# Second layer norm's factor from the first norm's moments in a fused attention and mixture-of-experts kernel

## The edit

The first norm's moments now give both factors. With v the variance of the mixed rows, the first is (v + eps)^-1/2; the second is that of the rows times that of the rows after it, ((1 + eps) v + eps^2)^-1/2, and it is applied to the mixed rows and their mean, not to the normalised rows. Two logarithms and one exponential over both make the factors, in the place where the first factor was made. The normalised rows are still written, and no longer measured.

```diff
+        eps_sq_col = sb("eps_sq_col", [P, 1])
...
+            def both_inverse_stds(b):
+
+                a.wait_ge(aggregated[0], b + 1)
+                a.activation(log_var[:, 0, :], mean_var[:, 0, :, 1], ACT.Ln, bias=eps_col[:, 0:1])
+                a.activation(log_var[:, 1, :], mean_var[:, 0, :, 1], ACT.Ln, bias=eps_sq_col[:, 0:1], scale=1.0 + EPS).then_inc(logged[0], 1)
+                a.wait_ge(logged[0], b + 1)
+                a.activation(rstd[:, 0:2, :], log_var[:, 0:2, :], ACT.Exp, scale=-0.5).then_inc(rstd_done[0], 1)
+
...
             feature_exp(Body(-2, False))
-            inverse_std(0, 0)
+            both_inverse_stds(0)
             feature_exp(Body(-1, True))
-            inverse_std(1, 0)
...
-            inverse_std(0, 1)
-            inverse_std(1, 1)
+            both_inverse_stds(1)
...
                         bias_qk(body, 2)
-                    if g == 3 and body.front:
-                        inverse_std(1, body.i + 2)
...
                     if g == 2 and body.front:
-                        inverse_std(0, body.i + 2)
+                        both_inverse_stds(body.i + 2)
...
+            v.memset(eps_sq_col[:], EPS * EPS)
...
             def normalise(n, t, dst, src):
-                return v.tensor_scalar(dst, src, mean_var[:, n, t, 0:1], rstd[:, n, t:t + 1], ALU.subtract, ALU.mult)
+                return v.tensor_scalar(dst, src, mean_var[:, 0, t, 0:1], rstd[:, n, t:t + 1], ALU.subtract, ALU.mult)
...
-            def moments_x1(b):
-                apart(v, setup_vec, (x1_done, b + 1))
-                moments(1, b, [x1_all[:, bass.ds(b * TB + t, 1), :] for t in range(TB)])
-
             def second_norm(body):
                 b = body.i + 2
-                v.wait_ge(rstd_done[1], b + 1)
+                v.wait_ge(rstd_done[0], b + 1)
                 at_least(v, a_filled, body.after("normed"))
                 for t in range(TB):
-                    last = normalise(1, t, normed[:, t:t + 1, :], x1_all[:, bass.ds(b * TB + t, 1), :])
+                    last = normalise(1, t, normed[:, t:t + 1, :], mixed[:, t:t + 1, :])
...
                 first_norm(b)
-                moments_x1(b)
-                aggregate(1, b)
                 second_norm(body)
...
                     if g == 3:
-                        if body.front:
-                            aggregate(1, i + 2)
                         if body.prev:
                             aggregate(2, i - 1)
...
                             add_attention(body)
-                        if body.front:
-                            moments_x1(i + 2)
                         if body.prev:
                             moments_hidden(body)
```

## What the kernel has to compute

```python
def _layernorm(x, axis=-1, eps=1e-05):
    m = jnp.mean(x, axis=axis, keepdims=True)
    v = jnp.var(x, axis=axis, keepdims=True)
    return (x - m) / jnp.sqrt(v + eps)

def layer_norm(x, w, b, eps=1e-05):
    mu = jnp.mean(x, axis=-1, keepdims=True)
    var = jnp.mean(jnp.square(x - mu), axis=-1, keepdims=True)
    return (x - mu) * lax.rsqrt(var + eps) * w + b

x = _layernorm(x + _L0_attn_ref(x, ...))                 # random-feature mixing, exp features
h = x + attention(layer_norm(x, ln1_w, ln1_b), ...)      # 16 heads of 8, softmax over 256 keys
x = _layernorm(x + h + moe_ff(layer_norm(h, ln2_w, ln2_b), ...))   # 8 experts, top 2, gelu, 128 -> 512 -> 128
```

## Baseline

| | before |
|---|---|
| median of 3 runs | 650.73 us (647.38 to 653.42) |
| profiled execution, span | 648.9 us |
| TensorE matmul busy | 518.1 us (80%) |
| VectorE busy | 464.1 us (72%), 1524 instructions |
| ScalarE busy | 366.0 us (56%), 843 instructions |
| GpSimd busy | 262.2 us (40%) |
| chain that ended last | PE 51%, DVE 18%, ACT 9%, issue 8%, DMA 6% |

### Profiler output for the unedited kernel

One profiled execution on the slowest core, in us unless ns is written; L12 is line 12 of the kernel. 1 busy time (PEld: TensorE's weight loads), 2 busy tenths in 40 slices (PEclk: granted clock), 3 DMA queues, 4 the chain that ended last, 5 costly groups with the idle time before them and its releaser, 6 DMA issues.

```text
span 648.9 us, 15488 instructions
## 1 busy us (share of the span) xinstructions
PE 518.1 (80%) x3679; PEld 371.1 (57%) x3680; DVE 464.1 (72%) x1524; ACT 366.0 (56%) x843; POOL 262.2 (40%) x386
## 2 busy tenths in 40 slices
PE   4266688998988899898989889519999999999700
PEld 2243556665766666566656656306767777677600
DVE  7446378889889988988988868446666666666556
ACT  3454557776776667677776757304444444444427
POOL 9200022454255235525533452522444454454551
PEclk9999689999999999999999989859999999999955
DMA  4277533124214312431232540021111111111094
GB/s 102 82 234 229 160 98 103 62 67 114 86 35 109 105 58 63 113 94 49 84 109 69 178 114 14 22 66 52 54 52 55 53 55 51 52 54 57 30 271 122
DMA packets 61906, 58.06 MB, mean 89 GB/s; under 512 B 7376, under 2 KB 56144, under 8 KB 61616
## 3 DMA queue, kind: packets, MB, share of 16 engines
q1 hardware_dynamic: 54384, 41.19, 23.3%
q0 software_dynamic: 4544, 9.39, 4.1%
q10 hardware_dynamic: 2944, 7.08, 3.4%
HBM read 33.04 MB, written 24.59 MB: 89 GB/s over the span
## 4 chain that ended last, share of the span: by engine, by line
PE 51%; DVE 18%; ACT 9%; issue 8%; DMA 6%; DVEq 3%; POOL 2%; ACTq 2%; SPq 1%; POOLq 0%
PE bank L859 8%; PE bank L872 7%; PE bank L729 7%; PE bank L696 7%; PE bank L715 5%; DVE row_max L1184 4%; ACT probs L981 4%; PE bank L865 4%; PE bank L667 3%; DVE max_parts L1200 2%; DMA key_pack<-spill 2%; PE bank L704 2%; ACTq L998 2%; DVE stats L1114 2%; DVEq L1416 2%
## 5 line engine op out<-in xcount | busy, mean ns | idle before, releaser
L1184 DVE TENSOR_REDUCE row_max<-bank 128x2 f32<-128x512 f32 x256 | 170.3, 683 | 51.6 <-PE bank L696 50.4
L981 ACT ACTIVATE probs<-bank 128x512 f32<-128x512 f32 x256 | 147.4, 600 | 17.3 <-PE bank L715 12.9
L696 PE MATMUL bank<-key_pack,query_pack 96*128 96x512 f32 x256 | 112.3, 451 | 28.0 <-DMA key_pack<-spill 14.3
L715 PE MATMUL bank<-query_pack,key_pack 128*128 128x256 f32 x512 | 115.1, 311 | 14.2 <-ACT query_pack L967 10.6
L614 POOL DMA_INDIRECT result_dram<-probs,goes_to x71 | 69.2, 975 | 98.6 <-DVE probs L1428 94.6
L583 POOL DMA_INDIRECT sorted_dram<-rows,place_i x64 | 64.2, 1003 | 108.1 <-DVE rows L1277 93.5
L715 PEld LDWEIGHTS bank<-query_pack,key_pack 128*128 128x128 f32 x512 | 88.6, 192 | 31.6 <-ACT probs L981 12.4
L1049 ACT ACTIVATE act<-up 128x512 f32<-128x512 f32 x71 | 44.7, 630 | 103.1 <-DVE up L1419 103.1
L1419 DVE TENSOR_TENSOR up<-bank,xt_all 128x512 f32<-128x512 f32 x71 | 49.1, 692 | 48.3 <-PE bank L859 45.7
L696 PEld LDWEIGHTS bank<-key_pack,query_pack 96*128 96x128 f32 x256 | 48.2, 193 | 61.7 <-DVE row_max L1184 36.7
L859 PE MATMUL bank<-w_sb,got_t 128*128 x142 | 76.7, 623 | 2.7 <-DVE got_t L1413 1.8
(11 more groups left out here) (160 smaller groups left out, 856.6 us busy)
## 6 DMA issues: line engine op xcount, KB each, us to landing
spill<-qk_hi SPq DMA_DIRECT2D x32, 256.0 KB, 2.3
query_pack<-spill SPq DMA_DIRECT2D x16, 384.0 KB
key_pack<-spill SPq DMA_DIRECT2D x64, 96.0 KB
key_pack<-sorted_dram SPq DMA_DIRECT2D x71, 65.0 KB, 1.8
spill<-qk_lo SPq DMA_DIRECT2D x32, 128.0 KB, 2.0
w_sb<-w_dram ACTq DMA_DIRECT2D x1, 2048.0 KB, 9.3
xt_all<-b_dram ACTq DMA_DIRECT2D x1, 2048.0 KB, 7.5
probs<-result_dram SPq DMA_DIRECT2D x8, 256.0 KB, 4.3
```

The source lines that it names most:

```text
L696: pe.matmul(score_bank[u % 2][:, :], query_pack[body.p][0:96, g, qt * P:(qt + 1) * P], key_pack[body.p][0:96, h:h + 2, :], start=True, sto ...
L715: last = pe.matmul(exp_bank[j % 2][:, kt * SEQ:(kt + 1) * SEQ], key_pack[p][:, GH * gg + j, kt * P:(kt + 1) * P], query_pack[p][:, gg, :], ...
L981: a.activation(probs[:, GH * ((g + 1) % 2) + j, :, :], exp_bank[j % 2][:, :], ACT.Exp, scale=SCALE).then_inc(exp_done, 1)
L1184: v.reduce_max(row_max[g % 2][:, qt, 2 * pair:2 * pair + 2], score_bank[u % 2][:, :].rearrange("p (h k) -> p h k", h=2), AX.X).then_inc(sc ...
```

## Timing with the edit

The edit saved 0.5% of the run time.

The changed kernel took 646.73 us (median of 20 runs, 644.38 to 648.58) against 649.78 us before (20 runs, 646.32 to 653.42): ratio 0.995, 95% interval 0.9934 to 0.9966. That is a gain of 0.5%, 3.1 us; 6.7 us were forecast.

What follows compares the result with a forecast made beforehand. The prediction took VectorE as the limit at the end of g = 2, with TensorE, VectorE and ScalarE taking turns in the bodies. From 650.7 us it took 5.6 us for 14 bodies and 1.1 us at the start: 644.0 us, range 639.5 to 649.5.

Steps and rivals of the forecast that it cites:

- VectorE limits where the change acts: End of g = 2: VectorE is the limit; TensorE idles 0.78 us before a score matmul until VectorE's row maximum frees its bank.
- The 31.6 us that the forecast gave for such waits: Sum, between 100 and 420 us, of waits of the kind where TensorE idles until VectorE's row maximum frees a bank.
- The measuring of the normalised rows gives 0.48 us per body: Ahead of the first row maximum, VectorE loses the measuring of the normalised rows, counted at its full 0.48 us.
- The second logarithm costs about 0.2 us, and the first norm and the fourth exponential wait for it: In g = 2, one more ScalarE logarithm ahead of the factors adds about 0.2 us, delaying first norm and fourth exponential.
- The two aggregations give 0.18 us more where VectorE limits the second row maximum too: Half of four aggregations leaves VectorE ahead of the next row maximum: about 0.18 us, making about 0.46 us a body.
- So 0.4 us for each of 14 bodies, 5.6 us: Body term: between 0.28 and 0.46 us, plus some time for waits and register writes, taken as 0.4 us, 14 times.
- The allowance for waits and register writes that go: In the bodies, some unspecified time for removed waits and register writes, included in the 0.4 us a body.
- The start gives 1.1 us: Ahead of body 0, the second norm directly follows the first: 1.4 us less 0.2 us for the logarithm, taken as 1.1.
- The way to the other side: TensorE paces whole bodies; fourth exponential and its product come 0.25 us later in each: 654.2 us; no separate chance given.

## Looking back

### Why the prediction was right in direction and twice too large

The forecast was 644.0 us, 6.7 us less than 650.7; the kernel took 646.7 us, 3.1 us less than 649.8 (ratio 0.995, 0.9934 to 0.9966). **Main cause of the gain:** in g = 3, the last of a body's four groups of heads, VectorE with the two aggregations that went had limited six of the 14 bodies with a front, nearly every second one of the loop; each of these became 0.24 to 0.35 us shorter, of some 22.5 us, 1.6 us in all; and the start came 1.0 us earlier. **Main cause of its smallness:** the two measuring instructions were worth 0.19 us a body and not their 0.48 us, and the added logarithm took back 0.18 us.

- *VectorE limits where the change acts.* Right for the end of g = 2, the third group: there TensorE waited for the row maximum, 0.78 us before and 0.60 us after. The 31.6 us that the forecast gave for such waits are those of weight loads; the matmuls waited 10.2 us for row maxima between 100 and 420 us, in 14 waits. Right for g = 3 only in bodies 4, 6, 8, 10, 12 and 13.
- *The measuring of the normalised rows gives 0.48 us per body.* This is the step that failed most. 0.48 us is the length of two instructions by the profile, the last one's write included. They start 0.39 us before the following ones (223.53 to 223.92 us), and they stood between an addition and the measuring of its result. Without them VectorE starts that measuring 0.52 us after the addition's start, where an independent instruction starts after 0.33 us. So 0.39 us were work and 0.19 us of that filled a wait; 0.20 us were to be had. With the two instructions alone put back, the score matmul came 0.19 us later in each body of the loop, a pair took 45.15 us and not 44.70 us, and the kernel 650.5 us. The Trainium skill says in "VectorE: DVE Perf Modes", section "The DRAIN you can't avoid", that in eight copies a semaphore after each costs nothing extra against one after the last. This trace differs where an instruction waits for the semaphore of the one ahead of it: 0.52 us from start to start in the loop, 0.45 us in the bodies ahead of it, against 0.33 us for one that doesn't wait, and for this pair the measurement decides.
- *The second logarithm costs about 0.2 us, and the first norm and the fourth exponential wait for it.* Right: 0.18 us. With the second factor made in g = 3, the first norm and the score matmul came 0.18 us earlier in each body, and the kernel took 644.9 us, 0.7% under before; a pair of bodies took 44.53 us against 44.70 us. The forecast weighed this 0.2 us against 0.48 us; against 0.20 us it leaves nothing.
- *The two aggregations give 0.18 us more where VectorE limits the second row maximum too.* That VectorE limits there was right, for one body of two in the loop, and the size was not: it was 0.27 us. With two aggregations alone put back, that body went from 22.19 to 22.46 us, the other from 22.51 to 22.53 us, and the kernel took 647.7 us. They are 0.13 us long themselves (0.37 us for four, 0.24 us for two). The rest goes with a small instruction behind the row maxima, `max_parts`: with the aggregations it starts 0.38 us after GpSimd starts issuing an indirect DMA and takes 0.55 us, without them 0.25 us after and takes 0.17 us; the instruction behind it takes 0.2 us of that back. In the other body ScalarE's exponentials and TensorE limit g = 3 with or without the aggregations.
- *So 0.4 us for each of 14 bodies, 5.6 us.* Measured: 44.97 - 44.70 = 0.27 us a pair in the loop; bodies 2 to 13 became 1.7 us shorter together, 0.14 us each. The allowance for waits and register writes that go showed up nowhere.
- *The start gives 1.1 us.* Right by the trace: the first score matmul came 1.02 us earlier, and 0.7 to 1.2 us earlier in the kernels with the same start. With the change at the start alone the kernel took 648.6 us, ratio 0.9991 (0.997 to 1.0013), which doesn't tell 1.0 us from nothing.
- *The way to the other side: TensorE sets the pace, and the logarithm makes the kernel slower.* It did not come about, but half of it did: at the end of g = 2 the logarithm ate the whole gain. With the measuring put back, and the logarithm left in, the kernel was 0.2% slower than before (ratio 1.002, 1.0002 to 1.0037).

The sum in the measured terms is 1.7 + 1.0 = 2.7 us without what bodies 0 and 1 gave, where TensorE's clock stood low at different times in the two profiles; 3.1 us were measured, 2.2 to 4.3 us by the interval. That the time lay in the stated range although the gain was half of the forecast is owed to the width of the range, 10 us.

What stays open is why the two kinds of body differ. Their instructions are the same. In bodies 5, 7, 9 and 11 TensorE's queue shows a gap of 0.3 us or more, marked as issue, ahead of a weight load of the scores at the end of g = 3, in both kernels. Each of these bodies is the last of a turn of the loop and is followed by another turn. Body 13, after which the loop ends, and the bodies ahead of the loop don't show the gap there. In the changed kernel the first product with the values of the next body starts 7.49 to 7.62 us behind the start of the context's evacuation in these four bodies, and 7.14 to 7.22 us behind it in the others from body 2 to body 13. So the gap goes with the jump back to the loop's start; no run tested whether the jump makes it.

### What to carry to other kernels

An instruction that stands between a result and its reader on the same engine is worth what it adds beyond the wait that it fills: read the start-to-start time of the dependent pair with it and estimate it without, before you take its length for the gain. Where removed work is paid for by a small instruction on another engine, put that one where its engine waits, not in front of the value that everything waits for; here this was worth another 0.17 us in each pair of bodies (the ratios, 0.9932 against 0.995, point the same way, with intervals that overlap). A loop that is unrolled by two can have two limits: read both bodies before you multiply, and the bodies outside the loop too. And a removed instruction also moves those behind it against the other engines: here about half of what the aggregations gave came from that.

### What the runs showed of the hardware

A VectorE instruction on 128x8 values (`max_parts`) that started 0.24 to 0.25 us after GpSimd started issuing an indirect DMA took 0.17 us, in each body of the loop in the changed kernel. Started 0.36 to 0.39 us after, it took 0.54 to 0.57 us, in the kernel before and with two aggregations put back; started 0.43 to 0.45 us after, 0.48 to 0.51 us, with the measuring of the normalised rows put back. In the long cases it ended 0.93 us or so after GpSimd's start, where GpSimd's own instruction of 0.96 us ended too. So it seems to wait for GpSimd; what they share is not shown by these runs.

The second norm's two instructions on VectorE took 0.59 us in the kernel before and 0.90 us in the changed one, at the same size. What changed is their place against GpSimd's third norm: it had started 0.45 us before them, and now 0.12 us. With the measuring of the normalised rows put back, at 0.44 us, they took 0.59 us again. GpSimd's own two took 1.70 us before and 1.59 us in the changed kernel.

```profile
224.03 1.59 POOL L559 TENSOR_SCALAR rows<-hidden,mean_var,rstd 128x128 f32<-128x128 f32 x2
224.15 0.90 DVE L1130 TENSOR_SCALAR normed<-mixed,mean_var,rstd 128x128 f32<-128x128 f32 x2
```

In the changed kernel the chain of this stretch runs through ScalarE and TensorE, so this cost no time that can be seen. The Trainium skill says in "Perfetto Trace Analysis", section "Optimizing Scalar/DVE Operations", that GpSimd and VectorE share a read port of SBUF; slowing of one beside the other agrees with it, but no run here shows the port.

Single executions differ by more than the change is worth, and part of that is TensorE's clock. With the change at the start alone, one execution of 652.0 us had three bodies of 23.7 us in place of 22.5 us, each with a stretch of 4 us at a granted clock of 0.57 or 0.65. The last body with scores begins with a wait for its keys: 1.62 us in the kernel before, 2.00 us in the changed one. After it the granted clock fell, to the level of 1.2 GHz in part or all of a stretch, and for longer in the changed kernel. Stretches of 4 us, with the busy time of each engine and then the granted clock, of the kernel before:

```profile
384.00:388.00 4.00, 3.00 (x21) 1.27 (x21) 1.29 (x2) 0.39 (x2) 3.06 (x7) 0.70 0.05 15
388.00:392.00 4.00, 3.45 (x19) 2.79 (x19) 2.12 (x7) 2.72 (x6) 0.00 (x0) 0.87 0.00 0
```

and of the changed kernel:

```profile
380.00:384.00 4.00, 3.60 (x21) 1.70 (x21) 1.29 (x2) 0.40 (x2) 2.08 (x5) 0.50 0.01 2
384.00:388.00 4.00, 3.41 (x15) 2.93 (x16) 1.72 (x4) 2.50 (x5) 0.00 (x0) 0.67 0.00 0
```

By the start of the context's evacuation, once in each body, the changed kernel was 4.98 us ahead before this stretch and 3.55 us after it. Early on it had gained in the same way: the kernel before ran from 90 to 98 us at 0.76 and 0.81, the changed one at 1.00, and went from 1.63 to 3.30 us ahead in that body. The two nearly cancel in these two profiles. So a difference of two single spans was no measure here; the medians and the length of a pair of bodies were.
